# An attention and mixture-of-experts layer on one core: the phases' seams, the weight loads, the routing's place and the last block's output

## The chip, the cores and the metric

The kernel runs on one core of one Trainium2 chip. The metric is the device time of one execution in microseconds. Five engines work side by side, each through its own list of instructions: TensorE (PE; its weight loads are PEld), VectorE (DVE), ScalarE (ACT), GpSimd (POOL) and SyncE (SP, which here issues most DMAs). They wait for one another by semaphores only.

## The reference

Two residual layers over x of 16 batches by 512 tokens by 256 channels, in float32.

```python
x = x + layernorm(attention(layernorm(x), Wq, Wk, Wv, Wo))     # 8 heads, 4 kv heads, D = 128, RoPE, causal
x = x + layernorm(ffn(layernorm(x), ...))
# ffn, for rows xf of layernorm(x):
shared = silu(xf @ shared_w1.T) * (xf @ shared_w2.T) @ shared_w3.T          # hidden width 1024
scores = sigmoid(xf @ router_w.T)                                           # 8 experts
_, top_idx = top_k(scores + expert_bias, 2)
gates = scores * one_hot(top_idx).sum(-2)
h1, h2 = split(einsum('td,ehd->teh', xf, w12)); h = silu(h1) * h2 * gates   # width 256 per expert
out = shared + einsum('teh,edh->td', h, w3)
```

## The kernel before

It runs four phases with a barrier of all engines between them. The tokens are 16 blocks of 512 rows (4 tiles of 128).

1. attention_phase, not touched. It writes x1 (the first residual sum) to the output, its layernorm xn2 to DRAM, and leaves the router's logits on chip.
2. routing_phase. TensorE works through the shared feed-forward of blocks 0 to 7 (shared_ffn). Beside it VectorE computes the routing of all tokens, ScalarE and VectorE split the expert weights, and POOL, as soon as all places are known (semaphore routed), scatters the rows of xn2 to DRAM in the order of their experts (expert_rows), block by block through two buffers: load 512 KB, eight indirect DMAs, next block.
3. experts_phase. 136 tiles of sorted rows: load, turn, split, up (with the weights of the expert that tile_expert names), silu and product, turn, down, store to expert_results.
4. combine_phase. The shared feed-forward of blocks 8 to 15, and beside it, for all blocks c, POOL's gathers of both results of each row, VectorE's weighted sum (add_expert), moments and POOL's rstd, ScalarE's normalization, and POOL's accumulating store onto x1 in the output. The sums of two blocks, 2j and 2j+1, go beside the shared block j of the phase.

A float32 product is three passes of float32r matmuls over a high and a low part: ScalarE copies the high part, VectorE subtracts for the low part ("split").

A shared block has 8 units m. Per unit TensorE does up(m), 12 matmuls of 512 columns into two banks (h1_full, h2_full), and down(m-1), 12 matmuls of 256 columns. ScalarE does silu (gate_ready), VectorE the product hidden (hidden_ready), ScalarE the high split, VectorE the low split (h_lo), without which down(m) can't start. All lists are written by hand. `between(m)` is what an engine does for other purposes in a unit; on VectorE it stands between the product and the low split of unit m, on ScalarE ahead of silu of unit m. At a block's end stand up(7), down(6), the turn of the next block's rows (8 transposes), down(7). In the last block nothing is turned. Blocks are unrolled at both ends and looped in the middle (peeled, heads = 3).

The weights come through two staging buffers: load n waits for the low split of n-2.

```python
wait_if_any(sp, low, n - 1)
sp.dma_start(shape(stage[:, n % 2, :]), src).then_inc(loaded[n % 2], 16)
```

The second phase border, in words: the last tile's result is copied by ScalarE and stored by SP, SP waits for all stores to land, all engines meet, then SP loads the rows of block 8 (4.6 us in the median), TensorE turns them, ScalarE and VectorE split them, and up(0) can start. The first border is the same with four loads of sorted rows.

Of the kernel before, what the change touches and what calls it, by code (L numbers as in the profile page):

```python
# [7 lines left out]
F32 = mybir.dt.float32  # L8
F32R = mybir.dt.float32r
BF16 = mybir.dt.bfloat16  # L10
ALU = mybir.AluOpType
# [915 lines left out]
def shared_ffn(nc, ctx, name, xn2, shared_out, w1_s, w2_s, w3_s, ident, first_block, blocks):  # L927
# [10 lines left out]
    def ps(what):  # L938
        return ctx.enter_context(nc.psum_tensor(f"{name}_{what}", [P, T], F32))

# [3 lines left out]
    x_in = sb("x_in", [P, NT, C])  # L944
    xT = sb("xT", [P, 2, KC, T], F32R)
    gate = sb("gate", [P, 2, T])
    hidden = sb("hidden", [P, 2, T])
    h_s = sb("h_split", [P, 2, 2, T], F32R)
    out = sb("out", [P, NT, C])
    h1_ps = [ps("h1_ps0"), ps("h1_ps1")]  # L950
    h2_ps = [ps("h2_ps0"), ps("h2_ps1")]
    x_ps = [ps("x_ps0"), ps("x_ps1")]
    y_ps = [ps("y_ps0"), ps("y_ps1")]
    x_loaded, x_turned, xT_hi, xT_lo = sem("x_loaded"), sem("x_turned"), sem("xT_hi"), sem("xT_lo")
    h1_full, h2_full, gate_ready, hidden_ready = sem("h1_full"), sem("h2_full"), sem("gate_ready"), sem("hidden_ready")
    h_hi, h_lo, y_full, out_ready, stored = sem("h_hi"), sem("h_lo"), sem("y_full"), sem("out_ready"), sem("stored")
# [4 lines left out]
    class work:  # L961
# [4 lines left out]
        output_ready = out_ready  # L966

# [19 lines left out]
        def tensor(pe, j, last, before_up=lambda m: None, before_down=lambda m: None):  # L987
# [15 lines left out]
            def down(m):  # L1003
# [5 lines left out]
                for i in range(NT):  # L1009
                    for n, (a, c) in enumerate(PASSES):  # L1010
# [3 lines left out]
                                       stop=(m == units - 1 and n == 2), skip_group_check=True)  # L1014
                mm.then_inc(y_full, 1)
# [5 lines left out]
            if not last:  # L1021
                work.turn(pe, j + 1)
            down(units - 1)
# [9 lines left out]
        def scalar(act, j, last, between=lambda m: None):  # L1033
# [11 lines left out]
            if not last:  # L1045
                work.split_x_high(act, j + 1)
            act.wait_ge(y_full, (j + 1) * units)
# [11 lines left out]
        def vector(dve, j, last, between=lambda m: None):  # L1059
# [14 lines left out]
            if not last:  # L1074
                work.split_x_low(dve, j + 1)
            between(units - 1)
# [48 lines left out]
def routing_phase(nc, xn2, xs, logits, expert_bias, lanes, masks, shared_w, expert_w, shared_out,  # L1125
                  w1_s, w2_s, w3_s, w12_s, we3_s, ident, dest, gates, tile_expert):
# [3 lines left out]
    with ExitStack() as ctx:  # L1130
# [6 lines left out]
        shared = shared_ffn(nc, ctx, "sh0", xn2, shared_out, w1_s, w2_s, w3_s, ident, 0, half)  # L1137
# [33 lines left out]
        placed = sem("placed")  # L1171
# [12 lines left out]
        def to_split(j, m):  # L1184
# [807 lines left out]
```

## Time and profile before

| what | value |
|---|---|
| time, median of 3 runs | 2416.0 us (2414.94 to 2417.67) |
| the profiled execution: its time, its span | 2421.92 us, 2420.3 us |
| busy: PE, PEld, DVE, ACT, POOL | 2254.5, 1932.0, 1430.6, 1442.8, 946.6 us (93, 80, 59, 60, 39%) |
| routing phase, block 0's first matmul to the last | 1423.5 to 1745.3 us |
| experts phase, first to last matmul | 1753.5 to 2100.7 us |
| combine phase, first to last up or down matmul | 2110.7 to 2403.0 us |
| mean granted clock of TensorE over the span | 0.973 of 2.4 GHz |

Times in the rows are microseconds from the start of the span, except where ns is said. A busy engine is one with an instruction at work; what the engine waited for stands in brackets behind an instruction.

### The profile page before, as it was taken

Reading aid. Unit: us, or ns where it says so; the run is one execution under the profiler, and the core shown is the slowest. Engines: PE = TensorE matmul, PEld = TensorE weight load, DVE = VectorE, ACT = ScalarE, POOL = GpSimd, SP = SyncE. Lnnn points to the kernel's source line nnn. Section 1 sums busy time; section 2 is a strip of 40 time slices with the busy share of each in tenths; the row PEclk is TensorE's granted clock in tenths of the full one; section 3 lists DMA queues with packets and bytes.
Section 4 is the critical chain, followed back from the end, with each engine's and each line's share of the span. In section 5 each row is a group of like instructions: output and inputs, shape, how many; then the busy total and the mean of one; then the engine's idle time right before and its main releaser. Section 6 shows DMA issues by size and latency. Waiting matters only on the chain. (4 is left out here: it accounts for less than half of the span.)

```text
span 2420.3 us, 47033 instructions
## 1 busy us (share of the span) xinstructions
PE 2254.5 (93%) x13825; PEld 1932.0 (80%) x13827; DVE 1430.6 (59%) x3456; ACT 1442.8 (60%) x3613; POOL 946.6 (39%) x987
## 2 busy tenths in 40 slices
PE   5999999999999999999999758799899999899996
PEld 4888888888888888888888647588788888788885
DVE  5677677776677776777676447333344444366564
ACT  4777777777777777777777433333355555444443
POOL 3444444444444434444444100666300000166673
PEclk9999999999999999999999879799999999999998
DMA  4222332232233223223322122544233333346553
GB/s 124 71 71 65 87 87 69 61 87 66 68 82 87 69 69 87 62 68 82 87 68 67 57 89 89 189 142 145 92 94 104 104 102 104 124 118 145 145 144 71
DMA packets 180644, 226.44 MB, mean 94 GB/s; under 512 B 20081, under 2 KB 141426, under 8 KB 180594
## 3 DMA queue, kind: packets, MB, share of 16 engines
q1 hardware_dynamic: 157554, 175.45, 25.9%
q0 software_dynamic: 23040, 50.35, 8.0%
q8 instruction: 28, 0.46, 0.1%
q14 instruction: 22, 0.18, 0.0%
HBM read 89.93 MB, written 85.46 MB: 72 GB/s over the span
## 5 line engine op out<-in xcount | busy, mean ns | idle before, releaser
L884 POOL TENSOR_TENSOR kq<-roped,kq 128x512 fp32r<-128x512 f32 x192 | 247.5, 1289 | 386.0 <-ACT kq L504 386.0
L998 PE MATMUL sh_h_ps<-sh_xT,shared_w_split 128*128 128x512 f32 x1536 | 385.4, 403 | 6.3 <-DVE sh_xT L1056 6.0
L356 PE MATMUL s_ps<-kq 128*128 128x512 f32 (+3 forms) x1536 | 329.3, 338 | 28.8 <-POOL kq L884 28.8
L998 PEld LDWEIGHTS sh_h_ps<-sh_xT,shared_w_split 128*128 128x128 f32 x1536 | 289.5, 194 | 69.1 <-issue 6.7
L878 POOL TENSOR_TENSOR roped<-rope_c,wq_in 128x512 f32<-128x512 f32 x192 | 248.0, 1292 | 244.4 <-DMA wq_in<-rope_s 216.4
L511 ACT ACTIVATE probs<-s_ps,neg_max 128x512 f32<-128x512 f32 (+3 forms) x512 | 267.8, 532 | 86.4 <-DVE neg_max L678 83.9
L672 DVE TENSOR_TENSOR pT<-t_ps,pT 128x512 fp32r<-128x512 f32 (+3 forms) x512 | 231.0, 482 | 135.9 <-ACT pT L504 135.1
L382 PEld LDWEIGHTS o_ps<-pT,v_split 128*128 128x128 f32 x1536 | 247.3, 192 | 53.5 <-DVE pT L672 17.9
L356 PEld LDWEIGHTS s_ps<-kq 128*128 128x128 f32 x1536 | 239.7, 193 | 54.4 <-issue 37.4
L382 PE MATMUL o_ps<-pT,v_split 128*128 128x512 f32 (+3 forms) x1536 | 271.5, 326 | 4.5 <-DVE pT L672 2.6
L504 ACT ACTIVATE pT<-t_ps 128x512 fp32r<-128x512 f32 (+3 forms) x512 | 201.9, 435 | 109.4 <-PE t_ps L368 107.8
L520 ACT ACTIVATE probs<-probs,row_inv 128x512 f32<-128x512 f32 (+3 forms) x512 | 265.4, 559 | 2.5 <-DVE row_inv L686 2.0
L678 DVE TENSOR_REDUCE neg_max<-s_ps 128x1 f32<-128x512 f32 (+3 forms) x512 | 231.1, 483 | 23.4 <-PE s_ps L358 22.2
L1011 PEld LDWEIGHTS sh_y_ps<-shared_w_split,sh_h_split 128*128 128x128 f32 x1536 | 202.0, 194 | 53.4 <-DVE sh_h_split L1072 41.6
L1011 PE MATMUL sh_y_ps<-shared_w_split,sh_h_split 128*128 128x256 f32 x1536 | 212.9, 289 | 33.7 <-DVE sh_h_split L1072 33.5
L1066 DVE TENSOR_TENSOR sh_hidden<-sh_h_ps,sh_gate 128x512 f32<-128x512 f32 x128 | 88.4, 691 | 224.3 <-PE sh_h_ps L998 176.0
L395 PE MATMUL y_ps<-wo_split,oT 128*128 128x256 f32 x1536 | 209.0, 288 | 5.9 <-ACT yn L557 5.9
L1534 PE MATMUL e_h_ps<-w_split,e_xT 128*128 x816 | 213.1, 397 | 0.5 <-DVE e_xT L1632 0.5
L368 PE MATMUL t_ps<-mask_in,probs 128*128 128x128 f32 x1280 | 197.5, 277 | 14.7 <-DVE pT L672 13.3
L329 PE MATMUL ring<-xnT,wq_split 128*128 128x512 f32 x768 | 209.2, 408 | 0.0
L395 PEld LDWEIGHTS y_ps<-wo_split,oT 128*128 128x128 f32 x1536 | 193.7, 192 | 11.7 <-issue 9.1
L1044 ACT ACTIVATE sh_h_split<-sh_hidden 128x512 fp32r<-128x512 f32 x128 | 80.9, 632 | 187.0 <-DVE sh_hidden L1066 187.0
(157 smaller groups left out, 3809.1 us busy)
## 6 DMA issues: line engine op xcount, KB each, us to landing
wq_in<-rope_s SPq DMA_DIRECT2D x384, 128.0 KB, 2.3
expert_rows<-filler SPq DMA_DIRECT2D x136, 128.0 KB, 2.0
e_x<-expert_rows SPq DMA_DIRECT2D x136, 128.0 KB, 2.0
expert_results<-e_y SPq DMA_DIRECT2D x136, 128.0 KB, 1.7
x_in<-_attn_hidden_states_dram SPq DMA_DIRECT2D x16, 512.0 KB, 4.1
x_res<-_attn_hidden_states_dram SPq DMA_DIRECT2D x16, 512.0 KB, 5.6
out_dram<-yn SPq DMA_DIRECT2D x16, 512.0 KB, 3.5
xn<-wkv_in SPq DMA_DIRECT2D x16, 512.0 KB, 3.4
```

What stands on the lines that cost most here:

```text
L356: pe.matmul(bank[:, c0:c0 + keys], kq[:, p % 2, 1 + h, a, i * P:(i + 1) * P], kq[:, p % 2, 0, c, 0:keys], start=(n == 0), stop=False)
L382: mm = pe.matmul(o_ps[:, j * P:T], v_s[:, a, j, p * D:(p + 1) * D], pT[:, c, h, j, j * P:T], start=(j == 0 and m == 0), stop=(j == NT - 1 ...
L395: mm = pe.matmul(y_ps[i // 2][:, (i % 2) * C:(i % 2 + 1) * C], oT[:, a, h, i * P:(i + 1) * P], wo_s[:, c, 2 * p + h, :], start=(p == 0 and ...
L511: ex = act.activation(probs[:, u, c0:c0 + keys], s_ps[(p * NU + u) % 2][:, c0:c0 + keys], ACT.Exp, bias=neg_max[:, u, n:n + 1], accum_out= ...
L520: nm = act.activation(probs[:, u, c0:c0 + keys], probs[:, u, c0:c0 + keys], ACT.Copy, scale=row_inv[:, u, n:n + 1])
L672: return dve.tensor_tensor(out, in_, high.bitcast(F32), ALU.subtract)
L678: mx = dve.tensor_reduce(neg_max[:, u, n:n + 1], s_ps[(p * NU + u) % 2][:, c0:c0 + (i + 1) * P], AX_X, ALU.max, negate=True)
L878: pool.tensor_tensor(roped[:, r, :], rope_c[:, r, :], rope_swapped[:, r, :], ALU.add).then_inc(rope_sum, 1)
L884: pool.tensor_tensor(kq[:, parity, j, LO, :], roped[:, r, :], kq[:, parity, j, HI, :].bitcast(F32), ALU.subtract).then_inc(kq_lo, 1)
L998: mm = pe.matmul(bank[:], w[:, a, k, m * P:(m + 1) * P], xT[:, c, k, :], start=(n == 0), stop=(n == 3 * KC - 1))
L1011: mm = pe.matmul(y_ps[i // 2][:, (i % 2) * C:(i % 2 + 1) * C], h_s[:, m % 2, a, i * P:(i + 1) * P], w3_s[:, c, m, :], start=(m == 0 and n ...
L1534: mm = pe.matmul(h_ps[r % 2], xT[:, r % 2, a, k, :], w12_s[:, bass.ds(e, 1), c, k, :].rearrange("p e n -> p (e n)"), start=(m == 0), stop= ...
```

## The change

- shared_ffn gets its banks, row buffers and stored semaphore from outside; eight PSUM banks are named once and shared by phases 2 to 4. The sorted-row helper expert_rows (load, turn, high, low) is made ahead of the routing phase and uses the shared block's row buffers.
- End of the routing phase: once all rows are scattered, SP loads the first four sorted tiles; TensorE turns two of them between down(6) and down(7) of the last block, and they are split there. The phase no longer waits for its last store; the combine phase's SP does.
- Start and end of the experts phase: SP first loads block 8's rows; at the end TensorE turns them between the hidden turn of tile 135 and down of tile 134; ScalarE splits them between its last two result copies. SP no longer waits for the stores; POOL waits for them ahead of its first gather in the combine phase.
- Expert weights: one split per unit over blocks 2 and 3 instead of two per unit in block 2. heads = 4.
- Routing: exp on ScalarE first, score and set_up on VectorE ahead of the first weight split, the rest spread anew. The rank counts are copied from PSUM in block 0; choose and the gates' sums (weigh) are separate steps; name_tiles is in block 1.
- Last block (15): no copy by ScalarE; VectorE adds the two banks of the shared result directly, the first as soon as the first half of down(7) is done (y_half); three of four tiles are normalized on ScalarE and get x1 added on VectorE, the fourth is done by VectorE alone; SP stores the two halves plainly. x1 of the block is loaded from the output earlier in the block.

```diff
@@ routing_phase, split of the expert weights
-            if isinstance(j, int) and j == 2:
-                n = len(expert_w) // units
-                return expert_numbers[m * n:(m + 1) * n]
+            if isinstance(j, int) and j in (2, 3):
+                n = (j - 2) * units + m
+                return expert_numbers[n:n + 1]
@@ routing_phase, SP
                 if isinstance(j, int) and j == 2:
-                    load_w(sp, expert_numbers[2:])
+                    load_w(sp, expert_numbers[2:units + 2])
+                if isinstance(j, int) and j == 3:
+                    load_w(sp, expert_numbers[units + 2:])
+                if last:
+                    for q in range(2):
+                        sp.wait_ge(rows_sent[q], half * 16 * NT * TOP_K)
+                    sp.wait_ge(*shared.all_turned)
+                    for r in range(RING):
+                        e_rows.load(sp, r, r)
                 shared.store(sp, j)
-            peeled(sp, half, work, heads=3)
-            shared.all_stored(sp)
-            for q in range(2):
-                sp.wait_ge(rows_sent[q], half * 16 * NT * TOP_K)
+            peeled(sp, half, work, heads=4)
@@ routing_phase, TensorE
-                    if isinstance(j, int) and j == 1 and m == 1:
+                    if first_ and m == 4:
                         ranks()
@@ routing_phase, VectorE, between(m)
                     if isinstance(j, int) and j == 1:
                         if m == 0:
-                            take_best(second)
-                            dve.tensor_tensor(chosen[:], first, second, ALU.add).then_inc(chosen_ready, 1)
+                            count()
+                            place()
+                        if m == 1:
+                            choose(0, first)
                         if m == 2:
-                            add_up(range(0, doublings // 2))
+                            weigh(0, first)
                         if m == 3:
-                            add_up(range(doublings // 2, doublings))
+                            choose(1, second)
                         if m == 4:
-                            count()
+                            weigh(1, second)
...
@@ experts_phase, TensorE, step
+                if isinstance(n, int) and n == TILES:
+                    pe.wait_ge(x_lo, TILES)
+                    shared.turn(pe, 0)
                 if exists(n - 2):
                     down(n - 2, (r - 2) % RING)
@@ combine_phase, POOL
             pool.wait_ge(consts, 1)
+            for r in range(RING):
+                pool.wait_ge(experts_stored[r], TILES // RING * 16)
             for q in range(2):
                 fetch(q, q, 1, True)
@@ combine_phase, VectorE, finish_last
                 dve.wait_ge(added, c + 2)
-                dve.wait_ge(shared.output_ready, (j + 1) * 2)
-                dve.tensor_tensor(from_shared[:, q], from_shared[:, q], shared.output[:], ALU.add).then_inc(summed, 1)
+                for n in range(2):
+                    tiles = from_shared[:, q, 2 * n:2 * n + 2, :]
+                    dve.wait_ge(*shared.result_full[n])
+                    ad = dve.tensor_tensor(tiles, tiles, shared.result[n][:].rearrange("p (i c) -> p i c", c=C), ALU.add)
+                    ad.then_inc(summed if n else half_summed, 1)
+                dve.wait_ge(half_summed, 1)
                 moments(c, q)
...
@@ combine_phase, SP, the end
+            sp.wait_ge(summed, LAST)
+            sp.dma_start(x1_last, last_rows).then_inc(x1_loaded, 16)
+            for n in range(2):
+                sp.wait_ge(half_ready[n], 2)
+                sp.dma_start(last_rows[:, 2 * n:2 * n + 2], from_shared[:, 1, 2 * n:2 * n + 2]).then_inc(last_stored, 16)
```

The list of VectorE in units 1 to 3 of block 0, before. sh_hidden is the product, the shared_w_split rows are low splits of shared weights, sh_h_split is the low split that down waits for; between them stands set_up in unit 1.

```order
430 L1119 TENSOR_TENSOR shared_w_split<-stage,shared_w_split 128x2x512
431 L1072 TENSOR_TENSOR sh_h_split<-sh_hidden,sh_h_split 128x512
432 L1066 TENSOR_TENSOR sh_hidden<-sh_h_ps,sh_gate 128x512
433 L1119 TENSOR_TENSOR shared_w_split<-stage,shared_w_split 128x1024
434 L1072 TENSOR_TENSOR sh_h_split<-sh_hidden,sh_h_split 128x512
435 L1066 TENSOR_TENSOR sh_hidden<-sh_h_ps,sh_gate 128x512
436 L1338 TENSOR_SCALAR x_tiles<-x_tiles 128x512
437 L1339 RECIPROCAL x_tiles<-x_tiles 128x512
438 L1340 TENSOR_TENSOR x_tiles<-x_tiles,route_bias 128x512
439 L1072 TENSOR_TENSOR sh_h_split<-sh_hidden,sh_h_split 128x512
```

The same place now, units 2 and 3; L1383 to L1385 are take_best, L1475 to L1379 the search for the second choice.

```order
438 L1125 TENSOR_TENSOR shared_w_split<-stage,shared_w_split 128x2x512
439 L1475 SCALAR_TENSOR_TENSOR x_tiles<-x_tiles 128x512
440 L1378 TENSOR_REDUCE route_best<-x_tiles 128x64
441 L1379 TENSOR_TENSOR route_sums<-x_tiles,route_best 128x512
442 L1076 TENSOR_TENSOR sh_h_split<-sh_hidden,sh_h_split 128x512
443 L1070 TENSOR_TENSOR sh_hidden<-bank,sh_gate 128x512
444 L1125 TENSOR_TENSOR shared_w_split<-stage,shared_w_split 128x1024
445 L1383 TENSOR_TENSOR route_sums<-route_sums,route_lane 128x512
446 L1384 TENSOR_REDUCE route_best<-route_sums 128x64
447 L1385 TENSOR_TENSOR x_tiles<-route_sums,route_best 128x512
448 L1479 TENSOR_TENSOR route_chosen<-x_tiles 128x512
449 L1076 TENSOR_TENSOR sh_h_split<-sh_hidden,sh_h_split 128x512
```

Units 2 and 3 held one weight split each; each now holds a routing step of three or four operations beside it, and unit 4 (rows 435 to 439 before) is free of the reciprocal.

TensorE's list at the end of the routing phase and the start of the experts phase, before:

```order
634 L1011 MATMUL sh_y_ps<-shared_w_split,sh_h_split 128x256 x12
635 L998 MATMUL sh_h_ps<-sh_xT,shared_w_split 128x512 x12
636 L1011 MATMUL sh_y_ps<-shared_w_split,sh_h_split 128x256 x24
637 L1130 UNCONDITIONAL_BRANCH
638 L1507 UNCONDITIONAL_BRANCH
639 L1514 MATMUL e_x_ps<-ident,e_x 128x128 x4
640 L1522 TENSOR_LOAD tile_expert x2
641 L1534 ISA
642 L1534 MATMUL e_h_ps<-w_split,e_xT 128x512
```

And now (rows_in is the buffer of the sorted rows, rows_T their turned and split form):

```order
651 L994 MATMUL bank<-rows_T,shared_w_split 128x512 x12
652 L1007 MATMUL bank<-shared_w_split,sh_h_split 128x256 x12
653 L1155 MATMUL bank<-ident,rows_in 128x128 x4
654 L1007 MATMUL bank<-shared_w_split,sh_h_split 128x256 x12
655 L1176 UNCONDITIONAL_BRANCH
656 L1574 UNCONDITIONAL_BRANCH
657 L1580 TENSOR_LOAD tile_expert x2
658 L1592 ISA
659 L1592 MATMUL bank<-w_split,rows_T 128x512
```

The four transposes moved from behind the barrier to between the last two downs.

ScalarE's list around the other border, before: e_y is the copy of a tile's result, then the barrier's branches, then the splits of block 8's rows.

```order
586 L1613 ACTIVATE e_y<-e_y_ps 128x256
587 L1604 ACTIVATE e_hT<-e_hT_ps 128x256
588 L1613 ACTIVATE e_y<-e_y_ps 128x256 x2
589 L1441 UNCONDITIONAL_BRANCH
590 L1784 UNCONDITIONAL_BRANCH
591 L1031 ACTIVATE sh_xT<-sh_x_ps 128x512 x2
592 L1040 ACTIVATE sh_gate<-sh_h_ps 128x512
```

And now:

```order
612 L1671 ACTIVATE e_y<-bank 128x256
613 L1662 ACTIVATE e_hT<-bank 128x256
614 L1671 ACTIVATE e_y<-bank 128x256
615 L1031 ACTIVATE c_T<-bank 128x512 x2
616 L1671 ACTIVATE e_y<-bank 128x256
617 L1519 UNCONDITIONAL_BRANCH
618 L1854 UNCONDITIONAL_BRANCH
619 L1040 ACTIVATE sh_gate<-bank 128x512
```

The two splits moved ahead of the last result copy and of the border.

## Rows read from the trace of the kernel before

**Rows 1.** Timeline (start us, us, engine, instruction, [idle before]): turns opening blocks 2, 4, 5

```profile
1497.93 1.04 PE L984 MATMUL sh_x_ps<-ident,sh_x_in 128*128 128x128 f32 x8
...
1602.14 1.03 PE L984 MATMUL sh_x_ps<-ident,sh_x_in 128*128 128x128 f32 x8
...
1637.29 1.03 PE L984 MATMUL sh_x_ps<-ident,sh_x_in 128*128 128x128 f32 x8
```

**Rows 2.** Groups by line, 1497 to 1603: busy us, mean ns | idle before, releaser

```profile
L1011 PE MATMUL sh_y_ps<-shared_w_split,sh_h_split 128*128 128x256 f32 x202 | 32.6, 319 | 21.6 <-DVE sh_h_split L1072 21.6
...
L1119 DVE TENSOR_TENSOR w_split<-stage,w_split 128x1024 fp32r<-128x1024 f32 x8 | 9.4, 1217 | 0.0
L1113 ACT ACTIVATE w_split<-stage 128x1024 fp32r<-128x1024 f32 x8 | 8.3, 1058 | 18.3 <-DMA stage<-in_L_ffn_w_dram 18.3
```

**Rows 3.** Timeline, border from the routing to the experts phase

```profile
1743.58 1.69 PE L1011 MATMUL sh_y_ps<-shared_w_split,sh_h_split 128*128 128x256 f32 x12 [0.76 <-DVE sh_h_split L1072]
...
1746.42 0.39 SPq L975 DMA_DIRECT2D shared_out<-sh_out  x1
...
1753.51 2.75 PE L1534 MATMUL e_h_ps<-w_split,e_xT 128*128 x6 [0.49 <-DVE e_xT L1632]
```

**Rows 4.** Timeline, start of the combine phase

```profile
2103.60 0.19 POOL L1740 COPY c_dest<-dest 128x8 int32<-128x8 int32 x1
...
2110.74 7.42 PE L998 MATMUL sh_h_ps<-sh_xT,shared_w_split 128*128 128x512 f32 x24 [1.41 <-DVE sh_xT L1056]
...
2118.80 0.16 DVE L1815 COPY c_gate<-gates 128x8 f32<-128x8 f32 x1
...
2122.18 1.60 PE L1011 MATMUL sh_y_ps<-shared_w_split,sh_h_split 128*128 128x256 f32 x12
```

**Rows 5.** Timeline of the end, and landings of L1761 and L304 (x1's last store)

```profile
2403.07 1.08 ACT L1050 ACTIVATE sh_out<-sh_y_ps 128x512 f32<-128x512 f32 x2 [2.51 <-PE sh_y_ps L1011]
2404.25 1.22 DVE L1860 TENSOR_TENSOR c_shared<-c_shared,sh_out 128x1024 f32<-128x1024 f32 x1 [2.98 <-ACT sh_out L1050]
...
2411.63 1.31 POOL L1761 DMA_DIRECT2D out_dram<-c_shared  x1 [2.40 <-ACT c_shared L1791]
...
DMA to landing us min/median/max: 5.8/5.8/5.8
...
DMA to landing us min/median/max: 3.0/3.0/3.0
```

**Rows 6.** DMA issues of the whole span: count, size, median us to landing

```profile
e_x<-expert_rows SPq DMA_DIRECT2D x136, 128.0 KB, 2.0
...
stage<-in_L_ffn_w_dram SPq DMA_DIRECT2D x8, 512.0 KB, 5.5
```

**Rows 7.** Timeline, block 0, unit 4 of the routing phase

```profile
1444.24 0.69 DVE L1066 TENSOR_TENSOR sh_hidden<-sh_h_ps,sh_gate 128x512 f32<-128x512 f32 x1 [1.79 <-PE sh_h_ps L998]
...
1449.42 0.69 DVE L1072 TENSOR_TENSOR sh_h_split<-sh_hidden,sh_h_split 128x512 fp32r<-128x512 f32 x1
...
1450.26 1.66 PE L1011 MATMUL sh_y_ps<-shared_w_split,sh_h_split 128*128 128x256 f32 x12 [1.85 <-DVE sh_h_split L1072]
```

**Rows 8.** Groups by line on VectorE, 1423 to 1510

```profile
L1323 DVE TENSOR_REDUCE route_best<-route_sums 128x64 f32<-128x512 f32 x2 | 1.4, 686 | 0.1
```

**Rows 9.** Timeline of POOL and its DMA landing: the scatter, first, second and last

```profile
1503.80 1.76 POOL L1225 DMA_DIRECT2D x_tiles<-xn  x2 [102.87 <-DVE gates L1383]
...
1534.11 0.82 POOL L1225 DMA_DIRECT2D x_tiles<-xn  x1
...
1723.63 0.97 POOL L1238 DMA_INDIRECT expert_rows<-x_tiles,dest_now  x1 [0.30 <-issue]
...
DMA to landing us min/median/max: 2.4/2.4/5.1
```

**Rows 10.** Timeline of TensorE behind an idle stretch in block 2

```profile
1510.78 2.93 PE L1011 MATMUL sh_y_ps<-shared_w_split,sh_h_split 128*128 128x256 f32 x12 [4.38 <-DVE sh_h_split L1072]
...
1513.50 4.55 PE L998 MATMUL sh_h_ps<-sh_xT,shared_w_split 128*128 128x512 f32 x12
```

More of the change, by code:

```diff
@@ L966, in shared_ffn @@
         output_ready = out_ready
+        result = y_ps
+        result_full = (y_half, 1), (y_full, blocks * units)
+        all_turned = x_turned, blocks * KC
+        all_up = h2_full, blocks * units
         def load(sp, j):
@@ L1014, in down @@
                                        stop=(m == units - 1 and n == 2), skip_group_check=True)
+                    if last and m == units - 1 and i == 1:
+                        mm.then_inc(y_half, 1)
                 mm.then_inc(y_full, 1)
@@ L1425, in between, with rows_low @@
                         if m == 6:
-                            choose(0, first)
-                        if m == 7:
-                            choose(1, second)
-                    if isinstance(j, int) and j == 2 and m == 0:
-                        name_tiles()
-                shared.vector(dve, j, last, between)
+                            name_tiles()
+                def rows_low():
+                    for r in range(2):
+                        e_rows.low(dve, r, r)
+                shared.vector(dve, j, last, between, rows_low)
@@ L1434, in _, with experts_phase @@
+            score()
+            set_up()
             split_low(dve, range(2))
             shared.split_x_low(dve, 0)
[L1436 to L1439 removed]
+            add_bias()
+            find_best()
+            peeled(dve, half, work, heads=4)
+def experts_phase(nc, xs, ys, w12_s, we3_s, ident, tile_expert, banks, e_rows, stored, shared):
     with ExitStack() as ctx:
@@ L1490, in _ @@
         def _(sp):
-            for r in range(RING):
-                sp.dma_start(x_t[:, r], tile_of(xs_tiles, r)).then_inc(loaded[r], 16)
+            shared.load(sp, 0)
             def step(n, r):
@@ L1648, in step, with combine_phase @@
                 if exists(n + 2):
-                    x_low(n + 2, r)
-            x_low(0, 0)
-            x_low(1, 1)
+                    e_rows.low(dve, n + 2, r)
+                if isinstance(n, int) and n == TILES:
+                    shared.split_x_low(dve, 0)
             tiles(dve, step)
-def combine_phase(nc, xn2, ys, shared_out, w1_s, w2_s, w3_s, ident, dest, gates, out):
+def combine_phase(nc, ys, shared_out, shared, first_shared, experts_stored, dest, gates, out):
     half = BLOCKS // 2
@@ L1721, in work @@
                         load_shared(2 * j + 2, 0, j + 1)
-            shared.load(sp, 0)
+            first_shared.all_stored(sp)
             load_shared(0, 0, 0)
@@ L1726, in _ @@
                 work(j, j == 0, j == half - 1)
-            for q in range(2):
-                sp.wait_ge(out_stored[q], half * 16)
+            last_rows = rows(out)[LAST]
+            sp.wait_ge(summed, LAST)
[3 more added lines that the diff above has]
+                sp.dma_start(last_rows[:, 2 * n:2 * n + 2], from_shared[:, 1, 2 * n:2 * n + 2]).then_inc(last_stored, 16)
+            sp.wait_ge(out_stored[0], half * 16)
+            sp.wait_ge(out_stored[1], (half - 1) * 16)
+            sp.wait_ge(last_stored, 32)
         @block.gpsimd
@@ L1800, in between @@
                         normalize(2 * j, 0)
-                shared.scalar(act, j, last, between)
+                shared.scalar(act, j, last, between, keep=not last)
                 if last:
-                    normalize(2 * j + 1, 1)
+                    act.wait_ge(rstd_ready, BLOCKS)
+                    for i in range(SCALED):
+                        act.activation(from_shared[:, 1, i, :], from_shared[:, 1, i, :], ACT.Identity,
+                                       bias=shift[:, i:i + 1], scale=rstd[:, i:i + 1]).then_inc(tile_normed, 1)
             peeled(act, half, work)
```

240 lines of the change are left out of this document (146 added, 94 removed).

## The prediction

> **What bounds the kernel now.** I read the profile in this order: the page's engine sums, the timeline of TensorE at each phase border, the groups of instructions by line in the stretch where TensorE has holes, the DMA issues, and last the chain of waits. TensorE is busy for most of the span, so only its holes can be won, together with the stretches at half clock that follow them. The transposes that open each shared block show where the holes are [rows 1]. A routing block that runs undisturbed takes 1637.29 - 1602.14 = 35.15 us. Blocks 2 and 3 together take 1602.14 - 1497.93 = 104.21 us, where two clean ones would take 70.30: 33.9 us are lost there. The groups of that stretch say how [rows 2]: the down matmuls (L1011) idle 21.6 us until VectorE has split the hidden values, ScalarE idles for the expert weights before it splits them, and the rest is half clock. The other holes are the borders: 8.2 us from the last shared matmul (1743.58 + 1.69 = 1745.27) to the first expert matmul at 1753.51 [rows 3], about 10 us before the combine phase's first matmul at 2110.74 [rows 4], and the tail behind the last matmul [rows 5]. A unit of a shared block (one up, one down) takes (35.15 - 1.04 - 0.4) / 8 = 4.21 us, the 0.4 being a small wait at the block's end.
>
> **The change, part by part.**
>
> *Expert weights over blocks 2 and 3 (to_split, SP).* Before, each unit of block 2 held two splits on ScalarE and VectorE and waited for two loads. Now units of blocks 2 and 3 hold one each. Two staging buffers remain, so load n still waits for the low split of n-2. The cycle over two units is: a load (5.5 us median [rows 6]), the high split 1.06 [rows 2], silu about 0.6, the product about 0.6, the low split 1.22 [rows 2]: 9.0 us, or 4.5 per unit against 4.21. That is 0.3 us over in each of eight units, 2.3 us in block 2. With half as many loads in flight beside the scatter a load should land sooner; at 4.4 us nothing is left over. I take 1.5 us. Block 3's w3 loads are half as large and its cycle fits. Gain 33.9 - 1.5 = 32.4 us, between 29 and 34. VectorE's share of one split per unit is hidden under the 3.3 us found next.
>
> *The routing spread.* Where VectorE held the reciprocal between a unit's product (1444.24) and its low split (1449.42), 5.18 us apart, TensorE idled 1.85 us [rows 7]. So the distance that costs nothing is 3.33 us. A routing operation over 128x512 takes 0.69, 0.72 with its own wait [rows 8]. Now the sigmoid and the reciprocal stand ahead of the phase's first split. There VectorE waits for the first weights anyway; four memsets go with them and block 0's first matmul, which waits for the second weights, should not move. Units 1 and 2 of block 0 hold 0.61 + 1.22 + 3 x 0.72 = 3.99 (0.66 over each), unit 3 holds one operation more, 4.68 (1.35 over). Against that unit 4 loses its 1.85. In block 1, unit 0 holds count and place, 3.3 us where take_best and its sum took 2.8: 0.5 more. The two rank matmuls only move from block 1 to block 0. Net 0.66 + 0.66 + 1.35 - 1.85 + 0.5 = 1.3 us lost. The name_tiles chain moves from block 2, where it hid in the big hole, to block 1 unit 6, where choose stood with the same 3.1 us: nothing.
> TensorE's own path of the routing phase is then 32.4 - 1.3 = 31.1 us shorter.
>
> *The scatter and the four loads of sorted rows.* POOL's scatter starts when the last gate is reduced. Before that is unit 7 of block 1, at 1503.80 [rows 9]; now it is unit 4. Unit 7's up ends 1.5 us ahead of 1497.93, unit 4 lies three units and choose's 0.6 earlier, at 1483.2; plus 0.8 and 0.5 of new stalls, less 0.45 of rank matmuls, plus 2.1 for the product and weigh: 1486.8 plus the POOL start of 0.4. The scatter moves 16.6 us forward. It ran from 1503.80 to its last issue at 1723.63 plus 2.4 of landing, 1726.0 [rows 9], so it now ends at 1709.4 if its pace is the same. SP loads the sorted rows behind it: two issues of 0.45 and 2.0 to land [rows 6], 1712.3; four transposes 0.5, then the last down of 1.7: 1714.5. TensorE's own path gives 1745.27 - 31.1 = 1714.2. The two meet, and every further gain on one is blocked by the other. I take 30 us for the phase. Before, the scatter ended 20 us ahead of the phase and mattered to nobody.
>
> *Routing to experts.* The store's landing, the barrier after it, four loads, turns and splits stood between 1745.27 and 1753.51 [rows 3]. The turns now fill a hole of 0.76 us that stands before the last down [rows 3], so they cost nothing. What stays is ScalarE's two copies (1.08, as in the tail [rows 5]), SP's issue 0.39 [rows 3], a barrier that I estimate at 0.45 (store issue to first matmul took 7.09 us, of which landing, load, turn and split leave about that), and TensorE's load of the expert number, bounded by 0.2 and 1.0: first matmul 2.5 us after 1745.27. 5.7 us less; the half clock that follows hits two up groups instead of one, 1.1 us more. I take 5 us, between 4.3 and 6.8.
>
> *Experts to combine.* TensorE's first matmul could start near 2103.6 instead of 2110.74, 7 us earlier. But VectorE's unit 1 of the first block holds add_expert, which waits for eight gathers, and behind it in VectorE's queue stands the low split that the second down needs. POOL began at 2103.60; VectorE reached the add at 2118.80 without waiting, so the gathers were in by then [rows 4]. They still can't start before the last result is stored, and that is now later: the eight transposes (1.04) precede the last two downs on TensorE, and the two splits precede the last copy on ScalarE. The last copy comes some 1.4 us later, the barrier of 0.6 no longer follows it: gathers 0.8 us later. All eight were issued and landed some 12.8 us after 2103.60, now near 2117.2. The add then ends at 2118.9, the low split at 2119.6, so the second down starts at 2119.6 against 2122.18: 2.6 us won of 7. TensorE idles some 5 us before it, and after such an idle (4.38 us) a down took 2.93 and an up 4.55 [rows 10] where 1.69 [rows 3] and 2.8 (a unit of 4.21 less its down) are normal: 3.0 us lost, less the part of it that the add's own wait hides. Sum 0, between 1 lost and 3 won.
>
> *The tail.* The last down ends at 2403.03. ScalarE's copy (1.08) goes, and the add of 1.22 [rows 5] becomes two of 0.69 from PSUM, the first under the second half of the down: moments start 1.7 us earlier. Then 3.4 us to the normalization as before; the first tile pair is ready 1.6 us after it, the second 0.7 later, against 2.07 for four tiles: issues at 2409.15 and 2409.85 against 2411.63. The accumulating store landed 5.8 us after its issue, a plain store of 512 KB in 3.0 [rows 5]; for a half I take 2.7 (bounds 2.0, what 128 KB take [rows 6], and 3.0). Landed at 2412.6 against 2417.4: 4.8 us, between 4.3 and 5.5. The x1 load runs in the units ahead and is hidden.
> The Trainium skill, "DMA: Bandwidth & Descriptors", section "Anatomy of one DMA", fits a DMA issued by GpSimd as 2.0 us plus bytes over 436 thousand per us, 3.2 us for these 512 KB. The trace has 5.8 and decides. By the page's figure, an estimate, the tail would give 2.4 and the sum would be 2379.
>
> **Sum:** 30 + 5 + 0 + 4.8 = 39.8 us. The profiled execution has a span of 2420.3 and a time of 2421.9, the median shown is 2416.0; the saving carries over: 2416.0 - 39.8 = 2376.
>
> **Rivals.**
> - *The scatter becomes the bound* (0.19). For it speaks that its margin here is nil and that its pace varies (below); against it, that it shares the DMA engines with fewer weight loads at a time. At 28.5 us for a pair of blocks instead of the (1723.63 - 1534.11) / 7 = 27.1 that seven pairs took [rows 9] it ends 12 us later, less a few: 2386.
> - *The gathers land early or the clock holds* (0.13): the combine phase keeps 3 to 5 us of its early start, and the expert border goes at full clock: 2370.
> - *The weights still bound two blocks, or the crowded units 1 to 3 drop the clock* (0.12): loads of 6.5 us give 0.8 us in each of 16 units, or a drop costs 2.8 us per stall: 2383.
> - *Slower or no change* (0.04): the scatter again, now over the point where it decides all. For no change it must end 40 us later than I have it, which is a pair time of about 32 us in eight pairs instead of 27; above that the kernel is slower, 2424 at 33. The slowest pair so far took 1534.11 - 1503.80 = 30.3 [rows 9], beside two weight loads in flight.
>
> **The numbers.** My forecast has 0.52. Its own range is 2371 to 2381 (sum of the bounds above). The range over the cases that leaves 2 in 10 out is 2367 to 2389. 0.2% is 4.8 us, about what a measurement can tell from no change. Only the last rival lies there: faster 0.96, same 0.02, slower 0.02.
>
> **What the new profile would show.** Right: blocks 2 and 3 near 36.5 and 35.2 us; POOL's first scatter load near 1487; the four loads of sorted rows issued within 2 us of the last scatter's landing and at most 1 us of TensorE waiting for them; first expert matmul 2 to 3.5 us after the last shared one; a hole of 5 us in TensorE before the second down of the combine phase, ended by VectorE, which waits for gathers; the last store landing 9 to 10 us after the last matmul. Wrong: ScalarE waiting on expert weights with TensorE holes in block 2; a TensorE wait of several us for sorted rows; no hole in the first combine block.

## The result, and the profile after

The changed kernel takes 2374.0 us (median of 4 runs, 2369.3 to 2378.0) against 2415.6 for the kernel before on the same chip: 41.6 us faster by the medians; ratio 0.9821, 95% interval 0.9807 to 0.9836. The forecast was 2376. In a later comparison of the same two kernels the ratio was 0.9840 (0.9826 to 0.9853), 37.8 us by the medians. The profiled execution has a span of 2373.7, against 2420.3 before.

Block by block. Timeline of TensorE after, the transposes that open blocks 2, 3, 4 and 5 (L980 is L984 of before) [rows 1]:

```profile
1496.30 1.03 PE L980 MATMUL bank<-ident,rows_in 128*128 128x128 f32 x8
...
1532.11 1.03 PE L980 MATMUL bank<-ident,rows_in 128*128 128x128 f32 x8
...
1567.10 1.03 PE L980 MATMUL bank<-ident,rows_in 128*128 128x128 f32 x8
...
1602.18 1.03 PE L980 MATMUL bank<-ident,rows_in 128*128 128x128 f32 x8
```

Blocks 2 and 3 take 35.81 and 34.99 us, 70.80 together, where they took 104.21: 33.4 won, 32.4 forecast. The groups by line of that stretch, 1496 to 1567 (busy us, mean ns | idle before):

```profile
L1007 PE MATMUL bank<-shared_w_split,sh_h_split 128*128 128x256 f32 x196 | 26.2, 282 | 0.5 <-DVE sh_h_split L1076 0.5
L1119 ACT ACTIVATE w_split<-stage 128x1024 fp32r<-128x1024 f32 (+1 forms) x16 | 13.4, 838 | 10.7 <-DMA stage<-in_L_ffn_w_dram 10.7
```

The weights' DMA issues in it (count, size, median us to landing), and those of blocks 2 and 3 before:

```profile
stage<-in_L_ffn_w_dram SPq DMA_DIRECT2D x6, 512.0 KB, 4.7
...
stage<-in_L_ffn_w_dram SPq DMA_DIRECT2D x6, 512.0 KB, 5.1
```

The down matmuls idle 0.5 us instead of 21.6 [rows 2]. ScalarE still waits for weights, 10.7 us, but TensorE no longer stands still for it: the wait did not go, it spread over 16 units that have room for it. A load lands in 4.7 us instead of 5.1 in the same stretch; the 5.5 of [rows 6] is the median over all eight.

The scatter's first load, the end of the routing phase and the start of the experts, timeline after; rows_in<-expert_rows are the sorted rows [rows 3], [rows 9]:

```profile
1484.07 1.77 POOL L1276 DMA_DIRECT2D x_tiles<-xn  x2 [86.12 <-DVE gates L1453]
...
1703.88 1.12 POOL L1289 DMA_INDIRECT expert_rows<-x_tiles,dest_now  x1 [0.30 <-issue]
1706.53 1.77 SPq L1148 DMA_DIRECT2D rows_in<-expert_rows  x4
1708.65 0.75 PE L1155 MATMUL bank<-ident,rows_in 128*128 128x128 f32 x4 [0.98 <-DMA rows_in<-expert_rows]
1709.16 1.66 PE L1007 MATMUL bank<-shared_w_split,sh_h_split 128*128 128x256 f32 x12
1711.97 0.40 SPq L971 DMA_DIRECT2D shared_out<-sh_out  x1
1712.77 0.38 SPq L967 DMA_DIRECT2D c_in<-xn  x1
1714.92 2.92 PE L1592 MATMUL bank<-w_split,rows_T 128*128 x6 [4.10 <-issue]
1717.92 2.75 PE L1592 MATMUL bank<-w_split,rows_T 128*128 x6
```

TensorE waits 0.98 us for the sorted rows: scatter and matmuls do meet here. The first expert matmul comes 4.10 us after the last shared one, before 8.24, forecast 2.5. Two up groups run at half clock (granted clock 0.52 from 1714.9 to 1720.6), the level of 1.2 GHz.

The start of the combine phase [rows 4]: TensorE starts block 8 before GpSimd has begun to gather, and then stands behind VectorE's low split, which is queued behind the addition (L1893), and the addition waits for the gathers:

```profile
2066.50 5.84 PE L994 MATMUL bank<-c_T,shared_w_split 128*128 128x512 f32 x24 [1.85 <-PEq L1519]
...
2080.71 1.67 DVE L1893 SCALAR_TENSOR_TENSOR c_shared<-c_experts,c_gate,c_shared 128x256 f32<-128x256 f32 x4 [7.56 <-DMA c_experts<-expert_results,c_dest]
...
2083.03 2.93 PE L1007 MATMUL bank<-shared_w_split,rows_T 128*128 128x256 f32 x12 [6.49 <-DVE rows_T L1076]
2085.76 4.42 PE L994 MATMUL bank<-c_T,shared_w_split 128*128 128x512 f32 x12
```

The hole and the half clock behind it (granted clock 0.57 from 2083 to 2090, 1.00 from 2066.5 to 2074; the two groups take 2.93 and 4.42 us where 1.66 and 2.96 are usual) eat the early start: from the last expert up to block 9's turn it takes 2108.29 - 2059.43 = 48.86 us, before 2144.51 - 2095.75 = 48.76.

The end, timeline after, and the landing of the two last stores (L1793) [rows 5]:

```profile
2362.08 1.68 PE L1007 MATMUL bank<-shared_w_split,rows_T 128*128 128x256 f32 x12 [0.75 <-DVE rows_T L1076]
2363.55 1.28 DVE L1933 TENSOR_TENSOR c_shared<-c_shared,bank 128x512 f32<-128x512 f32 x2 [1.52 <-PE bank L1007]
2370.26 0.98 SPq L1793 DMA_DIRECT2D out_dram<-c_shared  x2
...
DMA to landing us min/median/max: 2.2/2.3/2.3
```

```profile
L1711 POOLq DRAIN  x1: 4082/4082/4082, 2368.4 to 2368.4; - x1
```

The same of before, with SyncE's:

```profile
L1659 POOLq DRAIN  x1: 8512/8512/8512, 2411.6 to 2411.6; - x1
...
L1659 SPq DRAIN  x1: 7/7/7, 2417.6 to 2417.6; - x1
```

From the last matmul's end (2363.76) to the span's end (2373.7) it is 9.94 us; before 2420.3 - 2403.03 = 17.27. Before, SyncE saw the last store landed at 2417.5 and GpSimd's drain ran on to 2420.1, 2.6 us behind the landing. After, GpSimd's drain runs from 2368.4 to 2372.5 while others work, and SyncE's halves land 2.3 us after their issue. That drain takes 4.1 us although GpSimd issued its last store 18 us earlier, at 2350.54: not all of a drain's length is a wait for a landing.

### The profile page after: what moved, and what is told of

It reads as the page before. It is cut to its first block and busy times, and to the rows that moved or that the text cites. A ratio compares the mean times of both kernels' runs of the same rounds, so it can differ in the third digit from the quotient of the medians.

```text
span 2373.7 us, 46868 instructions
## 1 busy us (share of the span) xinstructions
PE 2243.2 (95%) x13826; PEld 1920.4 (81%) x13827; DVE 1432.0 (60%) x3462; ACT 1440.9 (61%) x3610; POOL 943.8 (40%) x986
## 5 line engine op out<-in xcount | busy, mean ns | idle before, releaser
L1592 PE MATMUL bank<-w_split,rows_T 128*128 x816 | 214.6, 399 | 4.1 <-issue 4.1
L1070 DVE TENSOR_TENSOR sh_hidden<-bank,sh_gate 128x512 f32<-128x512 f32 x128 | 88.4, 691 | 201.2 <-PE bank L994 177.9
L994 PE MATMUL bank<-rows_T,shared_w_split 128*128 128x512 f32 x768 | 191.4, 400 | 3.7 <-DVE rows_T L1060 3.5
L994 PE MATMUL bank<-c_T,shared_w_split 128*128 128x512 f32 x768 | 190.2, 398 | 2.9 <-PEq L1519 1.9
L1693 DVE TENSOR_TENSOR e_hidden<-bank,e_gate 128x256 f32<-128x256 f32 x136 | 57.8, 425 | 204.8 <-ACT e_gate L1658 204.8
L994 PEld LDWEIGHTS bank<-rows_T,shared_w_split 128*128 128x128 f32 x768 | 142.0, 190 | 36.0 <-issue 4.4
L994 PEld LDWEIGHTS bank<-c_T,shared_w_split 128*128 128x128 f32 x768 | 141.2, 189 | 34.7 <-DVE c_T L1060 2.3
```

Of the source, the lines that this page charges most:

```text
L994: mm = pe.matmul(bank[:], w[:, a, k, m * P:(m + 1) * P], xT[:, c, k, :], start=(n == 0), stop=(n == 3 * KC - 1))
L1592: mm = pe.matmul(h_ps[r % 2], xT[:, r % 2, a, k, :], w12_s[:, bass.ds(e, 1), c, k, :].rearrange("p e n -> p (e n)"), start=(m == 0), stop= ...
```

## The experiments

Times are medians, with the ratio to the kernel before on the same chip. Executions of one kernel lie 3 to 12 us apart, so terms of a few us are read from the traces. "By the ratios" compares with the changed kernel's 0.9821; against the 0.9840 of its second comparison every such difference is 4.6 us smaller. "From the first turn" counts from the transposes that open block 0, since the attention phase, the same code in all, ended anywhere from 1411.2 to 1418.5.

**before_again.** No edit.

> The kernel before, unchanged, run and profiled again. The profile of before was of an execution of 2421.9 us, 6 us above the median of 2415.6. If that was a chance of that execution, this profile shows an attention phase some 2.6 us shorter (the turn of routing block 0 near 1415.8 instead of 1418.5) and a last block without the 2.3 us hole of TensorE before unit 2's down, and a time within 2 us of 2415.6. If the two things are the kernel's own, they show again.

2418.5 us, ratio 1.0002 (0.9993 to 1.0012). The first turn stood at 1416.44. The last block took 38.90 us from its turn to the last down instead of 42.01, with a hole of 0.80 instead of 2.30. From the first turn to the last routing down's end 326.85 us, in the first profile 326.81; from the last matmul's end to the span's end 17.55 and 17.27. So 3.1 us of the first profile's last block were that execution's, and the phase and the tail are the kernel's own.

**weights_only.** On the kernel before:

```diff
-            if isinstance(j, int) and j == 2:
-                n = len(expert_w) // units
-                return expert_numbers[m * n:(m + 1) * n]
+            if isinstance(j, int) and j in (2, 3):
+                n = (j - 2) * units + m
+                return expert_numbers[n:n + 1]
```

with SyncE's loads to match.

> The kernel before with one part of the change: one expert weight per unit over blocks 2 and 3 instead of two per unit in block 2. By my account TensorE's own path gets 32 us shorter, so its last routing down ends near 1713, but the scatter starts as before and lands near 1726; the sorted rows can only be loaded after it, so the first expert matmul comes about 4.5 us after that, near 1730.5 instead of 1753.5, with more half clock behind the longer wait: 21 us won, 2394.5. A rival in which the parts simply add up (the scatter has room) gives the whole 32: 2384. A rival in which the lost time sits in the scatter's DMA traffic and not in the weights gives under 10 us.

2402.4 us, ratio 0.9939 (0.9922 to 0.9955): 15 won. The last down ends at 1709.21, 30.5 us earlier counted from the first turn, and then TensorE waits. Counted so, the first expert matmul comes 16.5 us earlier, not 21 or more, because of one thing more in that border. Timeline, and the drain in the line that ends the phase:

```profile
1719.82 0.97 POOL L1240 DMA_INDIRECT expert_rows<-x_tiles,dest_now  x1 [0.30 <-issue]
...
1726.92 1.78 SPq L1494 DMA_DIRECT2D e_x<-expert_rows  x4
...
1731.40 2.92 PE L1536 MATMUL e_h_ps<-w_split,e_xT 128*128 x6 [0.43 <-issue]
```

```profile
L1130 POOLq DRAIN  x1: 12552/12552/12552, 1714.1 to 1714.1; - x1
```

GpSimd's drain ends at 1726.7, 6.8 us after the issue of its last scatter, while SyncE had seen the rows landed by 1722.5. The barrier between the phases waits for that drain, and the loads stood behind the barrier. The additive rival (2384) falls, and so does the one with under 10 us.

**two_per_unit.** The reverse edit on the changed kernel.

> The changed kernel with that one part taken back: two expert weights per unit in block 2. By my account block 2 takes 63 us again and block 3 41, TensorE's path is 33 us longer, the scatter waits for nobody and lands 30 us ahead of the phase's end, and the time is 2374.0 + 33 - 1 (the wait for rows that goes) = 2406. A rival in which the earlier scatter loads the DMA engines beside the weights: longer still, 2410. A rival in which the new spread alone frees VectorE for the weights: 2395.

2409.5 us, ratio 0.9956 (0.9938 to 0.9974), 33 us above the changed kernel by the ratios, and 33.3 from the first turn to the span's end in the traces. Timeline, the turns that open blocks 2, 3 and 4:

```profile
1498.41 1.03 PE L980 MATMUL bank<-ident,rows_in 128*128 128x128 f32 x8
...
1562.76 1.04 PE L980 MATMUL bank<-ident,rows_in 128*128 128x128 f32 x8
...
1603.54 1.03 PE L980 MATMUL bank<-ident,rows_in 128*128 128x128 f32 x8
```

Blocks 2 and 3 take 64.35 and 40.78 us, 105.13 together against 104.21 in the kernel before, so the earlier scatter beside them costs the weights 0.9 us at most; the rows are no longer waited for. The weights alone gave 15 us and all other parts without them give 8 (2417.3 before on this chip, the new ending and border among them); together they give 41. So the same edit on the weights is worth 15 us in the kernel before and 33 in the one with the other parts.

**scatter_late.** On the changed kernel:

```diff
                         if m == 4:
-                            weigh(1, second)
-                        if m == 6:
                             name_tiles()
+                        if m == 6:
+                            weigh(1, second)
```

> The changed kernel with the last reduction of the gates two units later (unit 6 of block 1; name_tiles takes its place in unit 4), so GpSimd starts the scatter 8.4 us later. If the scatter and TensorE's own path meet at the end of the phase, TensorE waits about 9 us for the sorted rows instead of 0.98 and the time rises one for one, by 8 us and up to 1 us of half clock more: 2382. If the scatter has room or makes up the time, the rise is under 2 us: 2375.

2382.3 us, ratio 0.9856 (0.9834 to 0.9879), 8.5 us above the changed kernel by the ratios. Its timeline at the end of the phase:

```profile
1716.16 1.19 PE L1155 MATMUL bank<-ident,rows_in 128*128 128x128 f32 x4 [9.18 <-DMA rows_in<-expert_rows]
1717.00 2.91 PE L1007 MATMUL bank<-shared_w_split,sh_h_split 128*128 128x256 f32 x12
```

Counted from the first turn, the last scatter issue stands 8.1 us later, and the wait for rows grew from 0.98 to 9.18 us: one for one. The scatter has no room left.

**old_tail.** The changed kernel with the last block's ending of before: ScalarE's copies (keep), one add, four normalizations, and

```diff
-                if c < LAST:
-                    add_to_output(c, q)
+                add_to_output(c, q)
```

> The changed kernel with the last block's ending of the kernel before: ScalarE copies the sum out of PSUM, one add, normalization, and one accumulating store of 512 KB by GpSimd. My prediction gave the new ending 4.8 us: 2378.8. The two profiles give 7.3 from the last matmul to the end, of which 2.7 us in the old one lie behind the landing of the store, where GpSimd's drain still runs (8.5 us from the store's issue): by that account 2381.3. If the 2.3 us hole in the last block of the kernel before also belongs to the old ending, 2384.

2378.7 us, ratio 0.9862 (0.9846 to 0.9878), 9.9 us above the changed kernel by the ratios or 5.3 by its second comparison, which can't separate the expectations. The traces can. The tail, from the last matmul's end to the span's end, is 17.72 us in its trace, in weights_only's 17.78, and with the new ending 9.85 to 9.94 in seven of nine profiles, 9.51 and 9.58 in the other two: 7.7 us. The last block is undisturbed (38.43), so its hole in the first profile did not belong to the ending.

**pool_halves.** The two plain half stores from GpSimd's queue instead of SyncE's, whose loop over n goes.

```diff
+            for n in range(2):
+                pool.wait_ge(half_ready[n], 2)
+                pool.dma_start(rows(out)[LAST][:, 2 * n:2 * n + 2],
+                               from_shared[:, 1, 2 * n:2 * n + 2]).then_inc(last_stored, 16)
```

> The changed kernel with its two last half stores (plain, 256 KB each) issued by GpSimd instead of SyncE. If what costs is that GpSimd issues a store and then drains, the end comes 2.7 us later for the drain and about 1 us for the slower issue and landing: 2377.5. If only the accumulation was slow, nothing changes by more than 1 us: 2374.5.

2374.9 us, ratio 0.9839 (0.9825 to 0.9852): the medians can't tell it from the changed kernel, and alone would fit the second expectation. The trace can: 13.29 us of tail, 3.4 more. The rows are GpSimd's drain and SyncE's, which starts when SyncE has seen both stores landed:

```profile
L1711 POOLq DRAIN  x1: 5756/5756/5756, 2363.9 to 2363.9; - x1
...
L1711 SPq DRAIN  x1: 7/7/7, 2367.2 to 2367.2; - x1
```

Both halves had landed by 2367.0; the drain ran on to 2369.7. Of the 7.7 us, then, 3.4 come from the queue that issues (2.7 of it the drain) and 4.3 from what stands ahead of the store and from its size and kind.

**numbers_early.** On the changed kernel, in the last routing block:

```diff
+                    if last and m == 4:
+                        for r in range(2):
+                            e_rows.regs.append(pe.alloc_register(f"tile_expert{r}"))
+                            pe.reg_load(e_rows.regs[r], tile_expert[0:1, r:r + 1])
```

and no load_expert(0), load_expert(1) in the experts phase.

> The changed kernel, with the first two expert numbers read into TensorE's registers in unit 4 of the last routing block instead of at the start of the experts phase. If the 2.15 us between SyncE's first instruction of the phase and the first expert matmul are these two reads, the 4.1 us gap at the border falls to about 2.2 and with it perhaps a part of the half clock behind it (two up groups of 2.9 and 2.7 us instead of 1.6): 2 to 4 us won, 2371, if the reads are hidden in the block; if they stall TensorE there by as much, nothing is won. If the 2.15 us are something else (the start of the new block's code), the gap stays 4.1: 2374.

2369.4 us, ratio 0.9816 (0.9801 to 0.9831). Timeline of TensorE at the border:

```profile
1708.61 1.66 PE L1007 MATMUL bank<-shared_w_split,sh_h_split 128*128 128x256 f32 x12
...
1712.51 2.27 PE L1597 MATMUL bank<-w_split,rows_T 128*128 x6 [2.24 <-PEq L1177]
```

The gap from the last down is 2.24 us instead of 4.10, and block 7, which holds the reads now, takes 38.5 us to its last down's end against 38.4: two reads of a number by TensorE at the start of a phase cost 1.86 us, and nothing that shows inside a block. The gap is 2.24 us in all four profiles with the early reads and 4.09 to 4.12 in the seven others with the new border.

**adds_later.** The combine phase's first block:

```diff
-                    if m in (1, 2):
-                        add_expert(2 * j, 0, j, m - 1)
-                    if m == 3:
+                    if m in ((3, 4) if first_ else (1, 2)):
+                        add_expert(2 * j, 0, j, m - (3 if first_ else 1))
+                    if m == (5 if first_ else 3):
                         moments(2 * j, 0)
```

and the normalization one unit later.

> The changed kernel, with the two expert additions of the combine phase's first block in units 3 and 4 instead of 1 and 2, its moments in unit 5 and its normalization on ScalarE before unit 6. The low split of unit 1 then stands behind nothing that waits for the gathers, so TensorE's hole of 6.5 us before the second down goes, and the half clock behind it (2.93 and 4.42 us instead of 1.7 and 2.95): 6.5 + 2.7 = 9 us, less up to 1 us for moments and an addition in one unit: 2366. If the gathers or the early start load something else (weights of the clock, the x loads), less: 2371.

2370.1 us, ratio 0.9819 (0.9806 to 0.9833). The 6.49 us hole is gone, and others stand in its place (timeline of the first and second block):

```profile
2093.59 1.80 PE L1007 MATMUL bank<-shared_w_split,rows_T 128*128 128x256 f32 x12 [2.10 <-DVE rows_T L1076]
2095.19 4.41 PE L994 MATMUL bank<-c_T,shared_w_split 128*128 128x512 f32 x12
...
2114.30 1.67 DVE L1893 SCALAR_TENSOR_TENSOR c_shared<-c_experts,c_gate,c_shared 128x256 f32<-128x256 f32 x4 [2.88 <-DMA c_shared<-shared_out]
2116.63 1.68 PE L1007 MATMUL bank<-shared_w_split,rows_T 128*128 128x256 f32 x12 [3.00 <-DVE rows_T L1076]
```

From the last expert up to block 10's turn: 81.65 us, against 84.98 and 84.18 in the two profiles of the changed kernel. Some 3 won of the 9 expected.

**after_again, best1, best2** (one chip). best1 joins numbers_early and adds_later, has block 9's additions one unit later too (units 6 and 7) and block 8's store ahead of block 10's gathers on GpSimd; best2 also delays block 10's additions, moments and normalization by a unit.

> The changed kernel, unchanged, beside the two candidates on the same chip: 2374, with a spread over its runs of 7 us or more, since the five profiles of it and its near variants have their first routing turn between 1411.2 and 1415.8 (all of the attention phase is the same code) and wait 0 to 3.6 us for the sorted rows. The tail from the last matmul to the end is 9.9 us as in four profiles so far.

> The changed kernel with the early read of the expert numbers and, in the combine phase's first block, the additions of block 8 in units 3 and 4, its moments in unit 5, the additions of block 9 in units 6 and 7 (one unit later than in adds_later, since there unit 5's addition stood 1.4 us waiting for gathers), and GpSimd issues block 8's store before the gathers of block 10, so that the load of block 10's shared rows, which waited for that store (2.9 us of VectorE in adds_later), comes early. Against after: 1.9 us for the expert numbers, 9 us for the hole and its half clock, none of the 2.1 + 1.5 and 3.0 us that adds_later gave back: 11 won, 2363. If the gathers of block 10 are now what comes late in unit 1 of the second block, 2 to 3 us less: 2366.

> As best1, and in the second block too the additions stand one unit later (2 and 3, moments in 4, normalization before unit 6), which gives the gathers of block 10 4.2 us more. If they were late in best1 this gains 2 to 3 us over it: 2363; if not, the two are the same within 1 us.

2374.0 (2371.0 to 2375.5), 2367.7 (2367.3 to 2371.7) and 2368.5 us (2362.5 to 2369.0); ratios 0.9840 (0.9826 to 0.9853), 0.9823 (0.9809 to 0.9836), 0.9817 (0.9804 to 0.9831). The last two are faster than the changed kernel too, by 4 to 6 us and not by the 11 expected; the intervals overlap a little. In best2, timeline:

```profile
2086.58 2.08 ACT L1868 ACTIVATE c_shared<-c_shared,c_shift,c_rstd 128x256 f32<-128x256 f32 x4 [3.36 <-POOL c_shift L1827]
2088.56 0.58 ACT L1040 ACTIVATE sh_gate<-bank 128x512 f32<-128x512 f32 x1
2092.36 2.64 PE L1007 MATMUL bank<-shared_w_split,rows_T 128*128 128x256 f32 x12 [2.12 <-DVE rows_T L1076]
```

ScalarE's normalization waits 3.36 us for GpSimd's factors and holds the silu of unit 6. The product, an addition and the low split stand behind that silu, and TensorE waits for the low split.

**best3.** best2 with the normalization of block 8 before unit 7: `if m == (7 if first_ else 6 if isinstance(j, int) and j == 1 else 5)` on ScalarE.

> As best2, with block 8's normalization on ScalarE before unit 7's silu instead of unit 6's. In best2 it stood there waiting for GpSimd's factors until 2086.58 and held silu, and behind it the product, the low split and TensorE for 2.12 us, with half clock behind. With the factors ready before the queue comes to it, that hole goes: 2.1 us and 1.1 + 0.7 us of half clock, 3.5 to 4 us less than best2's 2368, so 2364.5, 9 us under after's 2374. If the store of block 8 and the gathers of block 10 behind it are now late, 1 to 2 us come back in unit 2 of the second block: 2366.

On a third chip (before 2420.0 there) 2374.8 us, ratio 0.9813 (0.9800 to 0.9827), no different from best2, where 4 us less were expected. In this profile the hole moved once more, now to block 9, whose factors GpSimd gives out only behind block 10's eight gathers:

```profile
2114.84 2.07 ACT L1868 ACTIVATE c_shared<-c_shared,c_shift,c_rstd 128x256 f32<-128x256 f32 x4 [5.89 <-POOL c_shift L1827]
2119.61 2.93 PE L1007 MATMUL bank<-shared_w_split,rows_T 128*128 128x256 f32 x12 [5.21 <-DVE rows_T L1076]
```

## Why the forecast held, and the terms that missed

- **Routing phase, 30 us forecast.** Measured from the first turn to the end of the last down: 326.81 and 326.85 before, 295.01 and 295.57 after, 31.5 won. Right in mechanism: weights 33.4 (32.4), blocks 0 and 1 lost 1.0 (1.3), and the 0.98 of waiting for rows comes off. GpSimd's first scatter load came at 1484.07, 17.1 us earlier once the attention phase's 2.65 are taken off (16.6); TensorE waited 0.98 us for the rows. That the two paths bound each other is shown by scatter_late from one side and weights_only from the other. The rival that the scatter becomes the bound was near: in two of the later profiles the scatter took 216 us from first to last issue instead of 211.8 to 214.5, and TensorE waited 3.6 and 3.4 us.
- **Routing to experts, 5 us.** It gave 4.1 of gap, where 5.7 were forecast. The mis-sized term is TensorE's load of the expert number, which I bounded by 0.2 and 1.0: it took 1.86 (numbers_early). My 2.5 would have held with the two reads elsewhere. The other term, 1.1 us more of half clock, did not show: the first two ups took 2.92 and 2.75 in one profile of the changed kernel, 2.82 and 1.94 in the other, and 2.75 and 1.64, 2.92 and 2.91 in the two before (1.66 and 1.65 in best1).
- **The experts phase, not in the sum.** It got 1.0 us longer for a reason that nobody forecast: in its steady part an expert tile takes 2.547 us in both profiles of the changed kernel and 2.540 in all the others, those of its variants included; over 135 tiles that is 0.9 us. TensorE's granted clock is 1.00 there in the kernels before and after. What makes the difference stays open, and 0.9 us of what the variants won over the changed kernel is this.
- **Experts to combine, 0.** 48.76 and 49.48 before, 48.86 and 48.20 after. The hole forecast at 5 us was 6.49 in the first profile and 4.55 in after_again, and the durations behind it (2.93, 4.42) were those of [rows 10].
- **The tail, 4.8 us.** It gave 7.7. I counted to the landing of the store. The step that failed is "Landed at 2412.6 against 2417.4": the program before did not end at its landing but later, with GpSimd's drain, which SyncE and all others waited for. The rows were there, a span's end at 2420.3 against a landing at 2417.4, and I did not ask what filled the difference. A store's own price stands as taken: 5.8 us before, halves at 2.3 us now. The fit in the Trainium skill, "DMA: Bandwidth & Descriptors", "Anatomy of one DMA", gives as an estimate 3.2 us for 512 KB issued by GpSimd; by the traces the accumulating ones took 5.8 to 6.2 in both kernels, so the 2.4 us won by that figure was farther off than my 4.8.
- **The sum.** From two profiles of each kernel: 31.5 + 4.1 - 1.0 (first to last expert up, 343.0 before and 344.1 after) + 0.6 + 7.7 = 42.9 us. The spans of these profiles lie 46.2 apart on average; the rest is 2.4 in blocks 9 to 15 of the combine phase, more than half of it from the 3.1 of the first profile's last block, and 1.0 in the attention phase. The medians give 41.6 and 37.8, the forecast 39.8. So a term too large (the border), a loss left out (the experts phase) and two terms too small (the tail, the phase) partly made each other good: border and tail both lie outside the ranges I gave them, and that the total came within 2 us is in part luck. Between the terms and the medians 1 to 5 us stay open: executions of one kernel differ by more than that at places that the change doesn't touch.

## What to carry to other kernels

Where two chains end at one border, work out both: here the weights' edit was worth 15 us while the scatter stood late and 33 once it had moved. When a late transfer stands behind an in-order engine, moving the waiting instruction moves the hole to the next one in the ring (VectorE, then ScalarE, then GpSimd's own queue), so follow the whole ring before counting the gain.

## What the runs showed of the hardware

- GpSimd's drain behind a recent DMA outlasts the landing: 2.6 to 2.7 us after a store had been seen landed, plain or accumulating, and 6.8 to 7.0 us after the issue of the last indirect scatter (the landing of one took 2.4). With its last store issued 18 us before, it still took 4.1 us. What it does in that time is not shown.
- Identical code ended its attention phase between 1411.2 and 1418.5 us. The difference goes with the clock: from 1300 to 1340 us TensorE is busy for 39.4 of 40 us in the slowest and the fastest of these profiles, at a granted clock of 1.00 in both; from 1340 to 1380, where its work thins out (31.7 and 30.2 us busy), the mean granted clock was 0.79 in the slowest and 0.91 in the fastest. That is 7 us of spread in the times that no part of the change touches.
